# A graph layer with seven block products: row blocks finished in parts, statistics by column halves, first tile loaded behind the weights

## The edit

Each row block's scaling of `total_of` into `x1` is moved up: for the first eight row blocks of the output order behind the additions of RAW22, for the other eight behind the making of the last right and left sides. It is followed in each row block by bn_stats of the half of the columns that is then whole. Product A11_22 is no longer added to `total_of`, but straight to `x1` in 16 additions of 256 columns, and TensorE's last product waits for all 16 (`mid_ok`). `last_part` takes bn_stats of the other half of the columns alone and joins both halves in bn_aggr. At the head of the kernel SyncE waits for the last part of W_seq before it issues the loads of the tiles of adj.

```diff
+        two_stats = Nm[:, :, :].rearrange("p b c -> p (b c)")[:, 0:12 * NB].rearrange("p (b c s) -> p b c s", b=NB, c=2)
...
+            sp.wait_ge(w_in[KB - 1], 16)
             load_near(0)
             load_near(1)
...
+            def early_half(n):
+                return x1[:, out_block(n), 0:HD] if n < HB else x1[:, out_block(n), HD:D]
+
+            def late_half(n):
+                return x1[:, out_block(n), HD:D] if n < HB else x1[:, out_block(n), 0:HD]
+
+            def less_of(n):
+                return less_full[:, out_block(n):out_block(n) + 1]
+
+            def from_parts(n, sums):
+
+                b = out_block(n)
+                dve.wait_ge(more_sum, sums)
+                dve.wait_ge(less_ok, 1)
+                dve.scalar_tensor_tensor(x1[:, b, :], total_of[:, b, :], full[:, b:b + 1], x1[:, b, :],
+                                         ALU.mult, ALU.add).then_inc(most_ok, 1)
+                dve.wait_ge(most_ok, n + 1)
+                dve.bn_stats(two_stats[:, b, 0, :], early_half(n)).then_inc(early_stat, 1)
...
             add_of(RAW22, 1, 0, 0, 3 * PAIRS, ALU.add, beside=1)
+            for n in range(HB):
+                from_parts(n, 2 * PAIRS)
             mixed_of(A21_11, 4, r11, r12, ALU.add)
             add_of(A11_12, 0, 1, 0, 3 * PAIRS, ALU.add)
             add_of(A11_12, 0, 0, 0, 4 * PAIRS, ALU.subtract)
             mixed_of(A12_22, 5, r21, r22, ALU.add)
             difference(whole_left(A12_22), a12_, a22)
-            add_of(A11_22, 0, 0, 4 * PAIRS, 4 * PAIRS, ALU.subtract)
-            add_of(A11_22, 1, 1, PAIRS, 4 * PAIRS, ALU.subtract)
-            dve.wait_ge(more_sum, 6 * PAIRS)
-            dve.wait_ge(less_ok, 1)
-            for n in range(NB):
-                b = out_block(n)
-                dve.scalar_tensor_tensor(x1[:, b, :], total_of[:, b, :], full[:, b:b + 1], x1[:, b, :],
-                                         ALU.mult, ALU.add).then_inc(most_ok, 1)
+            for n in range(HB, NB):
+                from_parts(n, 4 * PAIRS)
+            dve.wait_ge(most_ok, NB)
+            for i in range(HB):
+                dve.wait_ge(m_done, PAIRS * A11_22 + i // 2 + 1)
+                for n in (i, HB + i):
+                    dve.scalar_tensor_tensor(late_half(n), place(A11_22, i), less_of(n), late_half(n),
+                                             ALU.mult, ALU.add).then_inc(mid_ok, 1)
+            dve.wait_ge(mid_ok, NB)
 
             def last_part(n):
...
-                stat(NB + n, x1[:, b, :])
+                dve.bn_stats(two_stats[:, b, 1, :], late_half(n)).then_inc(st_ok, 1)
...
+                dve.bn_aggr(mv[:, s, :], two_stats[:, b, :, :].rearrange("p c s -> p (c s)")).then_inc(mv_ok, 1)
...
             seventh(A21_11)
-            pe.wait_ge(more_sum, 6 * PAIRS)
+            pe.wait_ge(mid_ok, NB)
             seventh(A12_22)
```

More of the change, by code:

```diff
@@ L318, in build @@
         all_ok = sem("all_ok")
+        mid_ok = sem("mid_ok")
+        early_stat = sem("early_stat")
         norm_ok = sem("norm_ok")
@@ L1149, in _ @@
             difference(whole_left(A12_22), a12_, a22)
-            add_of(A11_22, 0, 0, 4 * PAIRS, 4 * PAIRS, ALU.subtract)
-            add_of(A11_22, 1, 1, PAIRS, 4 * PAIRS, ALU.subtract)
-            dve.wait_ge(more_sum, 6 * PAIRS)
-            dve.wait_ge(less_ok, 1)
-            for n in range(NB):
-                b = out_block(n)
-                dve.scalar_tensor_tensor(x1[:, b, :], total_of[:, b, :], full[:, b:b + 1], x1[:, b, :],
-                                         ALU.mult, ALU.add).then_inc(most_ok, 1)
+            for n in range(HB, NB):
[7 more added lines that the diff above has]
+            dve.wait_ge(mid_ok, NB)
             def last_part(n):
                 b, m = out_block(n), A21_11 if n < HB else A12_22
-                i, j = n % HB, 1 if n < HB else 0
+                i, s = n % HB, (NB + n) % 4
                 dve.wait_ge(m_done, PAIRS * m + (i // 2 + 1 if i < HB - 1 or m == A21_11 else PAIRS + 1))
[L1164 to L1167, removed]
+                dve.scalar_tensor_tensor(late_half(n), place(m, i), less_of(n), late_half(n),
+                                         ALU.mult, ALU.add).then_inc(all_ok, 1)
                 dve.wait_ge(all_ok, n + 1)
-                stat(NB + n, x1[:, b, :])
+                dve.bn_stats(two_stats[:, b, 1, :], late_half(n)).then_inc(st_ok, 1)
+                dve.wait_ge(st_ok, NB + n + 1)
+                dve.wait_ge(early_stat, n + 1)
+                dve.wait_ge(mv_ok, NB + n)
+                dve.wait_ge(rstd_ok, NB + n - 3)
+                dve.wait_ge(shift_ok, NB + n - 3)
+                dve.bn_aggr(mv[:, s, :], two_stats[:, b, :, :].rearrange("p c s -> p (c s)")).then_inc(mv_ok, 1)
             def scale_out(n):
```

## The computation

```
def _L0(x, adj):                       # x 2048 x 512, adj 2048 x 2048 (0 or 1, sparse), 16 heads of 32
    seq = (x @ W_seq).reshape(N, H, DH)
    scores = leaky_relu(seq@a1 [:, None] + seq@a2 [None, :], 0.2) + (1 - adj) * -65500
    hidden = softmax(scores) @ seq ...  # per head
    return elu(hidden @ W_out + b_out)

def _L1(x, C, A):                      # called with C = A = adj
    A = (A + A.T) * 0.5 + eye
    dinv = sum(A, axis=1) ** -0.5
    return (C @ (dinv[:, None] * A * dinv[None, :])) @ x

x = layernorm(x + _L0(x, adj, ...))
x = layernorm(x + _L1(x, adj, adj))    # both over the 512 columns
```

## Where the time went without the edit

| | us |
|---|---|
| median of three runs | 732.33 |
| the profiled execution's own time | 728.56 |
| its span | 726.8 |
| TensorE busy | 704.3 (97%) |
| VectorE busy | 573.3 (79%) |
| 684.60 to 698.60: VectorE busy of 14.00 | 13.66 |
| 698.60 to 712.90: VectorE busy of 14.30 | 13.58 |
| 712.90 to 726.80: TensorE busy of 13.90 | 0.00 |

### Profiler output for the unedited kernel

The page is one execution under the profiler, slowest core; times in us unless marked ns, Lnnn a source line. Parts: engine busy times, 40 slices in busy tenths (PEclk is TensorE's granted clock), DMA queues, the critical chain, the costliest instruction groups (busy, mean ns, idle before and its releaser), DMA issues.

```text
span 726.8 us, 24584 instructions
## 1 busy us (share of the span) xinstructions
PE 704.3 (97%) x11156; PEld 559.9 (77%) x11156; DVE 573.3 (79%) x795; ACT 479.7 (66%) x383; POOL 169.4 (23%) x226
## 2 busy tenths in 40 slices
PE   8999998999999999999999999999999999999992
PEld 4444898999999999999999995444444445888881
DVE  3389999999999999999999993999421412764896
ACT  1477999999999999999999902787400100521124
POOL 4047145221232221222212001455200000000035
PEclk9999999999999999999999999999999999999997
DMA  9997464424443333443334021222000000000014
GB/s 301 418 406 229 25 85 73 71 47 58 60 75 69 55 60 52 69 76 55 62 52 61 4 76 44 59 73 58 1 1 0 1 1 0 2 1 1 2 59 174
DMA packets 24286, 54.81 MB, mean 75 GB/s; under 512 B 2580, under 2 KB 6964, under 8 KB 22008
## 3 DMA queue, kind: packets, MB, share of 16 engines
q1 hardware_dynamic: 18048, 46.41, 19.1%
q0 software_dynamic: 5040, 4.75, 11.2%
q10 hardware_dynamic: 1096, 2.11, 0.8%
HBM read 62.16 MB, written 4.46 MB: 92 GB/s over the span
## 4 chain that ended last, share of the span: by engine, by line
PE 87%; ACT 4%; DVE 4%; DMA 3%; issue 1%; POOL 0%; SPq 0%; DVEq 0%; ACTq 0%; POOLq 0%
PE pb L1347 19%; PE pb L1404 15%; PE pb L1288 13%; PE pb L1438 10%; PE pb L1374 8%; PE pb L1200 7%; PE pb L1353 3%; PE pb L1355 3%; PE pb L1332 3%; ACT big L557 3%; PE pb L1350 2%; DMA out<-room 2%; DMA S<-in_L_gnn_W_seq 1%; DVE seq L1156 1%; DVE big L786 1%
## 5 line engine op out<-in xcount | busy, mean ns | idle before, releaser
L557 ACT ACTIVATE big<-rows,bcol 128x2048 int8<-128x2048 f32 x177 | 336.8, 1995 | 1.1 <-DMA rows<-a_rows 1.1
L1347 PE MATMUL pb<-room,big 128*128 128x132 f16 x2532 | 170.0, 220 | 0.0
L1347 PEld LDWEIGHTS pb<-room,big 128*128 128x128 fp8e4 x2532 | 150.3, 97 | 0.0
L786 DVE TENSOR_TENSOR big<-big,adjT 128x512 uint32<-128x512 uint32 (+1 forms) x200 | 149.6, 794 | 0.0
L1288 PE MATMUL pb<-room,adjT 128*128 128x66 f16 x3376 | 111.3, 196 | 0.9 <-DVE room L827 0.9
L1404 PE MATMUL pb<-big,S 128*128 128x512 f16 x512 | 110.7, 379 | 0.0
L1288 PEld LDWEIGHTS pb<-room,adjT 128*128 128x128 fp8e4 x3376 | 109.5, 98 | 1.1 <-DVE room L827 1.1
L781 DVE TENSOR_SCALAR big<-rows,negb 128x2048 uint8<-128x2048 f32 x79 | 101.8, 1301 | 1.4 <-DMA rows<-a_first 1.4
L1404 PEld LDWEIGHTS pb<-big,S 128*128 128x128 fp8e4 x512 | 50.1, 98 | 60.7 <-issue 0.6
L1087 DVE TENSOR_TENSOR rows<-pb,rows 128x512 f32<-128x512 f32 x16 | 11.0, 690 | 75.6 <-PE pb L1404 75.6
L492 POOL DMA_DIRECT2D S<-in_adj x32 | 46.3, 1447 | 96.2 <-DMA S<-in_adj 95.5
(11 more groups left out here) (174 smaller groups left out, 1080.6 us busy)
## 6 DMA issues: line engine op xcount, KB each, us to landing
rows<-a_rows SPq DMA_DIRECT2D x60, 256.0 KB, 3.3
big<-in_adj_turned SPq DMA_DIRECT2D x11, 1024.0 KB, 12.5
S<-in_adj POOLq DMA_DIRECT2D x32, 128.0 KB, 5.7
room<-in_x SPq DMA_DIRECT2D x16, 256.0 KB, 2.6
out<-room SPq DMA_DIRECT2D x16, 256.0 KB, 2.0
seq<-in_x_turned SPq DMA_DIRECT2D x2, 1024.0 KB, 20.6
adjT<-in_adj_turned SPq DMA_DIRECT2D x2, 1024.0 KB, 16.2
S<-in_adj_turned SPq DMA_DIRECT2D x2, 1024.0 KB, 19.9
```

Source lines behind the costliest of these rows:

```text
L557: act.activation(masks[:, slot, t, :].bitcast(i8), rows[:, 1 - slot, :], ACT.Relu, bias=steepb[:, t, bass.ds(h, 1)], scale=STEEP).then_inc ...
L786: dve.tensor_tensor(m, m, adjT[:, t0:t1, :].bitcast(u32), ALU.bitwise_and).then_inc(masked, t1 - t0)
L1347: last = pe.matmul(bank[:, at:at + GC], mask.bitcast(fp8), vals[:, k, jb, 0:GC], start=False, stop=stop, skip_group_check=True)
```

## Measured

Run time went up by 0.53%.

The changed kernel takes 734.69 us, the median of 12 runs (730.72 to 736.96); the kernel before takes 730.83 us in the 12 runs beside them (728.1 to 733.13). The ratio is 1.0053, with a 95% interval of 1.0032 to 1.0073: slower by about 3.9 us, a loss that is small but clear of the noise.

The account below looks back on a forecast made before the run. Bounds: VectorE's arrival at the first last part, followed by stores through two output buffers, and at the head the last weights. 732.3 + 2.6 (end) - 1.1 (head) = 733.8 us, range 730.0 to 737.0.

Parts of the forecast that it names:

- What was said of the end: Kernel's end: when VectorE reaches the first last part counts, not a last part's length; stores keep 2.94 us per two blocks.
- the 0.3 that was forecast: First last part, VectorE: its own statistics get shorter by 0.3 us, taken off the later start of about 2.9 us.
- TensorE's last product: TensorE near the end: starts some 3 us later, waiting for the additions, but ends before VectorE and the stores need it.
- The size of the half statistics: VectorE ahead of the last parts: statistics of 256 columns after each scaling, 0.35 to 0.4 us with the wait, about 6.2 us.
- The additions: VectorE ahead of the last parts: 16 additions of 256 columns, about 6.0 us, replace eight totalling 4.9 us: plus 1.1.
- The waits that the moved work fills: VectorE ahead of the last parts: moved work fills waits of 1.31 and 2.81 us, minus 4.1, some 0.3 more hidden.
- The head: Kernel's start: last weights land 0 to 2.5 us sooner with tiles behind them, TensorE's projections follow: minus 1.1 us.
- The strongest way to slower: VectorE: scaling with statistics 1.3 us, additions 0.48 us each; last parts reached 8 us late, kernel 740 us; slower overall 0.20.

## Looking back

### Why the prediction was right in its direction and too small in its size

The main cause of the loss: the change puts more work on VectorE ahead of the moment at which the first row block can be finished, and what follows that moment takes as long as before. VectorE reaches the first last part 4.13 us later (45.11 us instead of 40.98 after the last addition that both kernels share). With the half statistics taken off VectorE's path and statistics of all 512 columns put back into the last part, the stretch falls to 38.03 us and the kernel takes 728.88 us, against 734.69 for the change and 730.79 for the kernel before.

**What was said of the end held.** The prediction said that what counts is when VectorE gets to the first last part and not how long a last part takes. The distance from the first last part to the end is 28.16 us before, with last parts of 1.33 us, and 28.02 in the change without its wait at the head, with last parts of 1.05 to 1.11. In both of these profiles the chain there is store, write, store through two output buffers, 2.94 us for two row blocks, 1.47 for one. The shorter statistics brought the first write forward by 0.23 us (it starts 2.62 us after the first last part, 2.85 before), near the 0.3 that was forecast, and nothing more. GpSimd's small steps for a row block, 1.39 us apart, are almost as slow as the stores' 1.47; in the changed kernel's own profile the chain runs through VectorE and GpSimd up to 718 us and only then through the stores. No run here separates the two, so which of them holds the end is open; both are slower than the last part, which is all that the argument needs. It also held that TensorE's last product is off the path: with half of its matmuls left out TensorE ended at 713.7 instead of 721.2 us, and the kernel took 735.41 us.

**The size of the half statistics was too small.** The prediction took 0.35 to 0.4 us for a bn_stats of 256 columns together with the wait between scaling and statistics, about 6.2 us for 16. Measured, a scaling with its statistics takes 1.11 us against 0.67 alone: 0.44 each, 7.1 us. The instruction itself shows 0.43 us for 256 columns and 0.69 for 512, so half of the columns cost 62% of the time. The Trainium skill's page "VectorE: DVE Perf Modes", in the section "The TRN2 errata — SBUF-src ops pay a fixed extra latency per instruction", has a fixed cost per instruction in just this form, (N + 151) / 0.96 ns for a float32 tensor_tensor; an estimate by it for 256 columns is 0.424 us and for 512 columns 0.691, and the trace agrees for bn_stats, with 0.43 and 0.69. Splitting one instruction of 0.69 us into two of 0.43 makes the sum 0.17 us longer. On VectorE's path the 0.44 are two parts: 0.34 from the start of the statistics to the next scaling, just under the forecast, and 0.10 because the statistics start 0.77 us after the scaling whose result they read, where the next scaling alone started after 0.67. So it is the wait between the two that was sized too small.

**The additions were a little too small.** The prediction said plus 1.1 us for 16 additions of 256 columns in place of eight of 512. They took 6.34 us; the eight took 5.28 from start to start in the kernel before, 0.30 of it a wait, so the work grew by about 1.4 us.

**The waits that the moved work fills held.** Expected were 4.1 us and some 0.3 more, 4.4 in all; VectorE's waits for products of 1.31, 2.81 and 0.30 us were gone. The sum with the measured terms, 7.1 + 1.4 - 4.4, is 4.1 us, the 4.13 of the trace.

**The head was wrong.** The prediction counted minus 1.1 us there, because the weights of the first projection should land 0 to 2.5 us sooner with the loads of adj held back behind them. They landed at 12.09 us in the changed kernel and at 12.11 in the one before, and between 11.56 and 11.85 us in four more profiles, three with the wait and one without it. The wait alone, put into the kernel before, gave 730.99 against 730.79 us, ratio 0.999 (0.9967 to 1.0012), and the change without it took 734.67 us, the changed kernel's time. The DMA queues of the first 13 us show that the tiles' place was taken by other loads. Queue, kind, packets, MB and share of the engines' time, of the kernel before and then of the one after:

```profile
q1 hardware_dynamic: 702, 2.03, 41.4%
q10 hardware_dynamic: 684, 1.30, 27.7%
```

```profile
q1 hardware_dynamic: 576, 1.05, 23.9%
q10 hardware_dynamic: 1067, 2.06, 42.4%
```

With the wait the weights' own queue (q1, SyncE's) moved 1.05 MB instead of 2.03 and ScalarE's queue with the loads of x (q10) 2.06 instead of 1.30. That this is why the weights came no sooner is a reading and was not tried.

**The whole.** Forecast were plus 1.5 us, from 732.3 to 733.8; measured are plus 3.9, of which 1.2 are the mis-sized terms on VectorE and 1.1 the gain at the head that did not come. The time itself, 734.69 us, lies within 0.9 us of the forecast partly by luck: the later runs of the kernel before had a median 1.5 us below the three that the forecast started from, and that made up for more than half of what was missing in the sum. The highest chance was given to no change by the measure; a loss of 0.5% is small, but with an interval of 0.3% to 0.7% it is real.

**The strongest way to slower**, a kernel of 740 us, needed a scaling with statistics of 1.3 us and additions of 0.48 us each; they took 1.11 and 0.40.

### What to carry to other kernels

Before work is moved ahead of a point to make what follows it shorter, ask what paces what follows: here stores through two buffers took 1.47 us for a row block and GpSimd 1.39, so cutting VectorE's last part from 1.33 to 1.05 us was worth nearly nothing, and the 4.1 us added ahead of it were paid as 3.9. Moving work up into waits pays only up to the length of the waits: here 4.4 us of waits stood against 8.5 us of added work. When a change bundles several moves, look for the one that loses: the scalings moved up, without the split statistics, made the kernel 1.9 us faster (ratio 0.9959, 0.9937 to 0.9981).

### What the runs showed of the hardware that was not expected

TensorE's granted clock fell to its lower level of 1.2 GHz (0.50) in short stretches after idle time. With the wait at the head three profiles had it from about 12 to 16 us and one from 11 to 17, behind an idle time that the profile gives as 1.87 to 2.39 us, and the 42 matmuls behind it took 19.99 to 21.34 us instead of 18.29. The two profiles without the wait idled 1.59 and 1.74 us there and kept full speed. The length of the idle time alone does not tell: near 110 us TensorE waited 3.4 us in the kernel before and stayed at 1.00, while in the changed one it waited 2.6 us and stood at 0.50 from 112 to 114 us. In the changed kernel there was such a stretch at the end too, behind the 3.94 us wait for the additions: 0.50 from 705.6 to 708 us, and the last product took 15.57 us instead of 14.14, off the path.

The spread between the runs of one kernel goes with the clock. Of the 27 runs of the kernel before, the two with a mean granted clock of 0.993 took 728.01 and 728.03 us, the three with 0.986 took 732.67 to 733.2. The changed kernel's three runs at 0.987 took 735.34 to 736.96 against 731.59 and 732.17 of the two runs of the kernel before at 0.987. This fits the two profiled executions, at 0.993 and 0.987, which lay 7.4 us apart when the medians lay 3.9 apart.
